# Sixteen blocks of 504 rows in three slots, with GpSimd counting the landed loads

## The chip, the cores and the metric

The kernel runs on one core of a Trainium2 chip. The metric is the device time of one execution in microseconds (us). Before the change the median of three runs is 648.08 us (648.06 to 648.1).

## The reference

x is 8192 x 64, adj is 8192 x 8192, u is 8192 x 64, all float32. With P_DROP = 0.1:

```python
keep = (u >= P_DROP).astype(x.dtype)
x_drop = x * keep / (1.0 - P_DROP)
y = x + jnp.matmul(adj, x_drop)
out = (y - mean(y)) / sqrt(var(y) + 1e-05)      # over the last axis
```

adj is 256 MiB and each of its elements is used once, for 64 products.

## The kernel before

The host lays adj out transposed, so that a load brings, for 128 inner indices on the 128 partitions, the columns of some output rows. Each of the 64 inner chunks of 128 is one product: the weights are dropped[:, chunk, :] (128 x 64), the moving operand is a strip of raw (128 x 512), and two chunks (TILES = 2, a "pair") go to the two halves of the bank acc. A full block is 512 output rows (GROUPS = 4 groups of 128) and 32 pairs. There are 15 of them, then a block of 384 rows ("next") and one of 128 rows ("final").

raw has four slots (SLOTS) of 8 pairs, 4 MiB each. SyncE (SP) issues all loads: slot s of block b as soon as PE has multiplied slot s of block b - 1 (lines 121 to 124), so up to four loads are in the queue. One load is one contiguous 4 MiB piece of DRAM, 32 KiB per partition. The 384-row block comes in five parts (line 25, lines 126 to 129), the 128-row block in seven (line 28, lines 133 to 135); these are strided in DRAM, since each partition holds a longer row. All seven final loads are issued when the first part of the 384-row block has been multiplied.

PE waits for a slot on its own DMA semaphore (line 171), multiplies 8 pairs (line 152; each float32 product shows as two matmul records and two weight loads), and after the fourth slot waits for ScalarE, which copies acc to sums (line 197). Then four small products turn sums back and add the two halves (line 160, "turn"). DVE adds x (224), takes the statistics (228, 232, 235), GpSimd raises to the power -0.5 (276), DVE normalises (241). After every second block ScalarE issues a store of 128 partitions x 2 KiB (line 203). The turn of the 384-row block is placed behind the first final piece (lines 180 to 182). The last chain is: last final product, ScalarE copy (207), one product (187), DVE, GpSimd (279), DVE (256), a 32 KiB store (142).

PE and SP loop over the blocks in hardware (Fori, lines 121 and 169); the programs of ScalarE, DVE and GpSimd are written out block by block (lines 199 and 273), as are the 384-row block and the 128-row block on PE.

## Time and profile before

| | before |
|---|---|
| median of 3 runs | 648.08 us |
| profiled execution, whole | 648.88 us |
| its span (first to last instruction) | 647.0 us |
| granted TensorE clock, mean | 0.945 |
| PE busy | 507.6 us (78%) |
| DMA moved | 274.80 MB, mean 425 GB/s |
| adj_dram loads | 60 of 4096 KB, 31.5 us from issue to landing |

The span leaves 1.88 us of the profiled execution outside. Engines: PE is the matmul, PEld its weight load, DVE VectorE, ACT ScalarE, POOL GpSimd, SP SyncE; a q behind the name is its queue of DMA issues. "DMA share" is the mean busy share of the 16 DMA engines. L152 is line 152.

### The profile page before, as it was taken

The page shows a single profiled execution, that of the slowest core. Times are in us where ns is not written, and L with a number is a line of the kernel's source. Part 1 is how long each engine was busy: PE and PEld are TensorE (multiplying, and loading weights), DVE is VectorE, ACT ScalarE, POOL GpSimd, SP SyncE. Part 2 cuts the span into 40 slices and gives each one's busy share as a digit, 9 for nine tenths or more (in the row PEclk, how much of TensorE's full clock was granted, in tenths as well). Part 3 has the DMA queues.
Part 4 walks back from the last instruction along what each step waited for, and adds up shares of the span by engine and source line. Part 5 has one row for each costly group of instructions (what it writes and reads, how often), then busy time and mean ns, then how long its engine had stood idle before and what let it go on. Part 6 is the DMA issues. An engine that isn't in the chain of part 4 may idle for free.

```text
span 647.0 us, 5290 instructions
## 1 busy us (share of the span) xinstructions
PE 507.6 (78%) x2306; PEld 172.8 (27%) x2306; DVE 48.2 (7%) x227; ACT 10.8 (2%) x18; POOL 17.8 (3%) x27
## 2 busy tenths in 40 slices
PE   0578877987887967878778787878779878688797
PEld 0122222222232322223222232322223223122245
DVE  3100101010010100101000010100101001010001
ACT  0000000000000000000000000000000000000000
POOL 0000000000000000000000000000000000000000
PEclk9988999989988998899988899889988889898899
DMA  9999999999999999999999999999999999999995
GB/s 371 436 426 436 432 427 430 431 446 421 430 430 435 438 427 432 426 439 434 427 430 432 442 425 427 438 430 438 427 432 431 428 438 427 432 438 435 418 421 229
DMA packets 11958, 274.80 MB, mean 425 GB/s; under 512 B 1457, under 2 KB 1713, under 8 KB 3121
## 3 DMA queue, kind: packets, MB, share of 16 engines
q1 hardware_dynamic: 10944, 272.90, 98.2%
q10 hardware_dynamic: 1008, 1.84, 0.7%
q8 instruction: 3, 0.05, 0.0%
q14 instruction: 3, 0.02, 0.0%
HBM read 272.63 MB, written 2.10 MB: 425 GB/s over the span
## 4 chain that ended last, share of the span: by engine, by line
DMA 76%; PE 22%; issue 1%; SPq 0%; another core or an unknown queue 0%; DVE 0%; POOL 0%; POOLq 0%; DVEq 0%
DMA raw<-adj_dram 73%; PE acc L152 21%; DMA raw<-adj_next_dram 3%; PE final_acc L152 0%; SPq L120 0%; SPq L124 0%; POOL rstd L276 0%; PE turned L160 0%; POOLq L46 0%; DVE stats L228 0%; SPq L118 0%; SPq L117 0%; DVE rows L224 0%; DVE final_normed L256 0%
## 5 line engine op out<-in xcount | busy, mean ns | idle before, releaser
L152 PE MATMUL acc<-raw,dropped 128*64 128x512 f32 (+1 forms) x2048 | 482.6, 627 | 107.0 <-DMA raw<-adj_dram 106.6
L152 PEld LDWEIGHTS acc<-raw,dropped 128*64 128x64 f32 x2048 | 149.8, 145 | 427.4 <-issue 278.1
L224 DVE TENSOR_TENSOR rows<-turned,x_sb 128x256 f32<-128x256 f32 (+1 forms) x16 | 6.7, 421 | 562.3 <-PE turned L160 562.3
L276 POOL TENSOR_TENSOR rstd<-var_eps,minus_half 128x4 f32<-128x4 f32 (+1 forms) x16 | 16.0, 1000 | 621.4 <-DVE var_eps L235 621.4
L160 PE MATMUL turned<-join,sums 128*128 128x64 f32 x126 | 17.5, 281 | 10.3 <-ACT sums L197 10.3
L160 PEld LDWEIGHTS turned<-join,sums 128*128 128x128 f32 x126 | 15.3, 191 | 23.7 <-ACT sums L197 23.5
L197 ACT COPY sums<-acc 128x512 f32<-128x512 f32 (+1 forms) x16 | 9.3, 580 | 623.7 <-PE acc L152 623.7
L241 DVE TENSOR_SCALAR normed<-rows,moments,rstd 128x64 f32<-128x64 f32 x63 | 15.5, 310 | 17.9 <-POOL rstd L276 17.9
L168 PE MATMUL final_turned<-x_sb,eye 128*128 128x64 f32 x2 | 0.7, 447 | 18.1 <-DVE dropped L217 18.1
L228 DVE BATCH_NORM_STATS2 stats<-rows 128x6 f32<-128x64 f32 x63 | 9.6, 214 | 0.6
L152 PE MATMUL final_acc<-raw,dropped 128*64 128x128 f32 x128 | 7.4, 274 | 0.0
L152 PEld LDWEIGHTS final_acc<-raw,dropped 128*64 128x64 f32 x128 | 6.9, 137 | 0.6 <-DMA raw<-adj_final_dram 0.5
L232 DVE BATCH_NORM_AGGREGATE moments<-stats 128x2 f32<-128x6 f32 x63 | 6.0, 157 | 0.6
L168 PEld LDWEIGHTS final_turned<-x_sb,eye 128*128 128x128 f32 x2 | 0.5, 310 | 18.1 <-DVE dropped L217 18.1
L217 DVE TENSOR_TENSOR dropped<-dropped,x_sb 128x4096 f32<-128x4096 f32 x1 | 4.4, 4426 | 2.7 <-DMA x_sb<-x_dram 2.7
L213 DVE TENSOR_SCALAR dropped<-dropped 128x4096 f32<-128x4096 f32 x1 | 2.3, 2294 | 8.6 <-DMA dropped<-u_dram 8.6
L235 DVE TENSOR_SCALAR var_eps<-moments 128x4 f32<-128x4 f32 (+1 forms) x16 | 2.7, 170 | 0.5
L197 ACT ACT_TABLE_LOAD x1 | 1.3, 1283 | 0.7 <-PEq L304 0.7
L187 PE MATMUL final_turned<-join,final_sums 128*128 128x64 f32 x2 | 0.4, 299 | 0.4 <-ACT final_sums L207 0.4
L279 POOL TENSOR_TENSOR final_rstd<-final_var,minus_half 128x1 f32<-128x1 f32 x1 | 0.5, 549 | 4.5 <-DVE final_var L254 4.5
L187 PEld LDWEIGHTS final_turned<-join,final_sums 128*128 128x128 f32 x2 | 0.3, 188 | 0.6 <-ACT final_sums L207 0.6
L250 DVE BATCH_NORM_STATS2 final_stats<-final_turned 128x6 f32<-128x64 f32 x1 | 0.2, 232 | 3.0 <-PE final_turned L187 3.0
(14 smaller groups left out, 2.6 us busy)
## 6 DMA issues: line engine op xcount, KB each, us to landing
raw<-adj_dram SPq DMA_DIRECT2D x60, 4096.0 KB, 31.5
raw<-adj_next_dram SPq DMA_DIRECT2D x1, 3840.0 KB, 31.1
raw<-adj_next_dram SPq DMA_DIRECT2D x1, 3072.0 KB, 27.4
raw<-adj_next_dram SPq DMA_DIRECT2D x1, 2304.0 KB, 24.5
dropped<-u_dram SPq DMA_DIRECT2D x1, 2048.0 KB, 7.9
x_sb<-x_dram SPq DMA_DIRECT2D x1, 2048.0 KB, 12.3
raw<-adj_final_dram SPq DMA_DIRECT2D x2, 1024.0 KB, 15.6
raw<-adj_next_dram SPq DMA_DIRECT2D x1, 1920.0 KB, 17.6
```

The lines of the kernel that those rows point to most:

```text
L152: last = nc.tensor.matmul(sum_bank[t * D:(t + 1) * D, 0:width], dropped[:, t * PAIRS + q, :], raw[:, s, start:start + width], start=(q == ...
L160: last = nc.tensor.matmul(turned[:, i, :], sums[:, i * P:(i + 1) * P], join[:, :], start=True, stop=True)
L168: nc.tensor.matmul(final_turned[:, 0:D], eye[:, :], x_sb[:, CHUNKS - 1, :], start=True, stop=False)
L197: nc.scalar.copy(sums[:, 0:width], acc[:, 0:width]).then_inc(sums_ready, 1)
L213: nc.vector.tensor_scalar(dropped[:, :, :], dropped[:, :, :], P_DROP, 1.0 / (1.0 - P_DROP), ALU.is_ge, ALU.mult).then_inc(drop_scaled, 1)
L217: nc.vector.tensor_tensor(dropped[:, :, :], dropped[:, :, :], x_sb[:, :, :], ALU.mult).then_inc(x_dropped, 1)
L224: nc.vector.tensor_tensor(rows[:, 0:groups, :], turned[:, 0:groups, :], x_sb[:, b * GROUPS:b * GROUPS + groups, :], ALU.add).then_inc(rows ...
L228: last = nc.vector.bn_stats(stats[:, i, :], rows[:, i, :])
L232: last = nc.vector.bn_aggr(moments[:, i, :], stats[:, i, :])
L235: nc.vector.tensor_scalar(var_eps[:, 0:groups], moments[:, 0:groups, 1], EPS, None, ALU.add).then_inc(var_ready, 1)
L241: last = nc.vector.tensor_scalar(normed[:, b % STORED * GROUPS + i, :], rows[:, i, :], moments[:, i, 0:1], rstd[:, i:i + 1], ALU.subtract, ...
L276: nc.gpsimd.tensor_tensor(rstd[:, 0:groups], var_eps[:, 0:groups], minus_half[:, 0:groups], ALU.pow).then_inc(rstd_ready, 1)
```

## The change

The output rows are cut into 16 equal blocks of 504 rows (four groups of 126, since 504 = 4 x 126) and one of 128 rows; the 384-row block is gone. The output rows of a group are now on 126 partitions.

raw has three slots of 11, 11 and 10 pairs (5.41, 5.41 and 4.92 MiB). A load is no longer one contiguous piece: adj_dram is one array per block, 126 KiB per partition, and a slot is a strip of it (44352, 44352 or 40320 B per partition). Slot 2 of block 14 and all of block 15 come in parts (PARTS: 6, 5, 6, 5, 4, 3, 2, 1 pairs). The 128-row block comes in its seven parts as before, issued when slot 0 of block 15 has been multiplied.

GpSimd waits for the DMA semaphores and adds to one semaphore, landed, by which PE counts (8 counts a block); its power operation of a block is placed among these waits. ScalarE, DVE and GpSimd loop too. The turn follows each block directly, block 15's ahead of the first final piece. The last 128 rows of x come by a load of their own (32 KiB, behind x). Stores go out from 126 partitions. The total of adj bytes is the same.

The core of the diff:

```diff
-WIDTH = 512
-GROUPS = WIDTH // P
-BLOCKS = 15
-SLOTS = 4
-PER_PIECE = PAIRS // SLOTS
-ROW = PER_PIECE * TILES * WIDTH
-NEXT_WIDTH = 384
-NEXT_GROUPS = NEXT_WIDTH // P
-NEXT = [(0, 0, 0, 10), (1, 10, 10, 18), (2, 18, 18, 24), (3, 24, 24, 29), (2, 23, 29, 32)]
+ROWS = 126
+GROUPS = 4
+WIDTH = GROUPS * ROWS
+BLOCKS = CHUNKS // GROUPS
+PAIR = TILES * WIDTH
+SLOT_PAIRS = [(0, 11), (11, 22), (22, 32)]
+SLOTS = len(SLOT_PAIRS)
+SLOT = max(q1 - q0 for q0, q1 in SLOT_PAIRS) * PAIR
+PARTS = [(0, 0, 6), (0, 6, 11), (1, 11, 17), (1, 17, 22), (2, 22, 26), (2, 26, 29), (2, 29, 31), (2, 31, 32)]
+IN_SLOT = [sum(part[0] == s for part in PARTS) for s in range(SLOTS)]
 
 
 FINAL = [(0, 8), (8, 16), (16, 22), (22, 26), (26, 29), (29, 31), (31, 32)]
@@ -30,18 +31,19 @@
 
...
-    out_dram = out.rearrange("(p c) d -> p (c d)", p=P)
+    out_dram = out[0:ROWS * CHUNKS, :].rearrange("(p g) d -> p (g d)", p=ROWS)
...
+            def load_part(b, n):
+                s, q0, q1 = PARTS[n]
+                q_slot = SLOT_PAIRS[s][0]
+                sp.dma_start(raw[:, s, (q0 - q_slot) * PAIR:(q1 - q_slot) * PAIR],
+                             adj[b, :, q0 * PAIR:q1 * PAIR]).then_inc(part_loaded[n], DMA)
+            def load_slot(b, s):
+                q0, q1 = SLOT_PAIRS[s]
+                sp.dma_start(raw[:, s, 0:(q1 - q0) * PAIR],
+                             adj[b, :, q0 * PAIR:q1 * PAIR]).then_inc(raw_loaded[s], DMA)
             sp.dma_start(dropped[:, :, :], u_dram).then_inc(u_loaded, DMA)
             sp.dma_start(x_sb[:, :, :], x_dram).then_inc(x_loaded, DMA)
+            sp.dma_start(x_final[:, :], x[ROWS * CHUNKS:N, :]).then_inc(x_final_loaded, DMA)
             for s in range(SLOTS):
-                sp.dma_start(raw[:, s, :], adj[s]).then_inc(raw_loaded[s], DMA)
-            with sp.Fori(1, BLOCKS) as b:
+                load_slot(0, s)
+            with sp.Fori(1, BLOCKS - 2) as b:
                 for s in range(SLOTS):
                     sp.wait_ge(multiplied, (b - 1) * SLOTS + s + 1)
-                    sp.dma_start(raw[:, s, :], adj[b * SLOTS + s]).then_inc(raw_loaded[s], DMA)
-            pair = TILES * NEXT_WIDTH
-            for n, (s, q_slot, q0, q1) in enumerate(NEXT):
-                sp.wait_ge(multiplied, (BLOCKS - 1) * SLOTS + s + 1)
-                sp.dma_start(raw[:, s, (q0 - q_slot) * pair:(q1 - q_slot) * pair],
-                             adj_next[:, q0 * pair:q1 * pair]).then_inc(next_loaded[n], DMA)
-            sp.wait_ge(multiplied, BLOCKS * SLOTS + 1)
+                    load_slot(b, s)
+            for s in range(SLOTS - 1):
+                sp.wait_ge(multiplied, (BLOCKS - 3) * SLOTS + s + 1)
+                load_slot(BLOCKS - 2, s)
+            sp.wait_ge(multiplied, (BLOCKS - 2) * SLOTS)
+            for n, (s, q0, q1) in enumerate(PARTS):
+                if s == SLOTS - 1:
+                    load_part(BLOCKS - 2, n)
+            for n, (s, q0, q1) in enumerate(PARTS):
+                if q0 == SLOT_PAIRS[s][0]:
+                    sp.wait_ge(multiplied, (BLOCKS - 2) * SLOTS + s + 1)
+                load_part(BLOCKS - 1, n)
+            sp.wait_ge(multiplied, (BLOCKS - 1) * SLOTS + 1)
             pair = TILES * P
             for n, (q0, q1) in enumerate(FINAL):
                 sp.dma_start(raw[:, 0, q0 * pair:q1 * pair],
                              adj_final[:, q0 * pair:q1 * pair]).then_inc(final_loaded[n], DMA)
 
+            sp.wait_ge(normed_ready, BLOCKS)
+            sp.dma_start(out_dram[:, (CHUNKS - STORE_GROUPS) * D:CHUNKS * D],
+                         normed[:, :, :]).then_inc(last_stored, DMA)
             sp.wait_ge(normed_ready, BLOCKS + 1)
-            stored = (BLOCKS - 1) * GROUPS
-            sp.dma_start(out_groups(stored, GROUPS + NEXT_GROUPS),
-                         normed[:, 0:GROUPS + NEXT_GROUPS, :]).then_inc(next_stored, DMA)
-            sp.wait_ge(normed_ready, BLOCKS + 2)
-            sp.dma_start(out_groups(CHUNKS - 1, 1), final_normed[:, :]).then_inc(final_stored, DMA)
-            sp.wait_ge(next_stored, DMA)
+            sp.dma_start(out[ROWS * CHUNKS:N, :], final_normed[:, :]).then_inc(final_stored, DMA)
+            sp.wait_ge(last_stored, DMA)
...
-            def turn(groups):
-                for i in range(groups):
-                    last = nc.tensor.matmul(turned[:, i, :], sums[:, i * P:(i + 1) * P], join[:, :],
+            pe.wait_ge(x_dropped, 1)
+            pe.wait_ge(x_final_loaded, DMA)
+            pe.wait_ge(eye_ready, 1)
+            pe.wait_ge(join_ready, 1)
+            nc.tensor.matmul(final_turned[:, 0:D], eye[:, :], x_final[:, :], start=True, stop=False)
+            with pe.Fori(0, BLOCKS) as b:
+                for n, (s, q0, q1) in enumerate(PARTS):
+                    pe.wait_ge(landed, b * len(PARTS) + n + 1)
+                    last = multiply(acc, WIDTH, s, SLOT_PAIRS[s][0], q0, q1)
+                    if q1 == SLOT_PAIRS[s][1]:
+                        last.then_inc(multiplied, 1)
+                pe.wait_ge(sums_ready, b + 1)
+                for i in range(GROUPS):
+                    last = nc.tensor.matmul(turned[0:ROWS, i, :], sums[:, i * ROWS:(i + 1) * ROWS], join[:, :],
                                             start=True, stop=True)
                 last.then_inc(block_turned, 1)
-            pe.wait_ge(x_dropped, 1)
-            pe.wait_ge(eye_ready, 1)
-            pe.wait_ge(join_ready, 1)
-            nc.tensor.matmul(final_turned[:, 0:D], eye[:, :], x_sb[:, CHUNKS - 1, :], start=True, stop=False)
-            with pe.Fori(0, BLOCKS) as b:
-                for s in range(SLOTS):
-                    pe.wait_ge(raw_loaded[s], (b + 1) * DMA)
-                    first = s * PER_PIECE
-                    multiply(acc, WIDTH, s, first, first, first + PER_PIECE).then_inc(multiplied, 1)
-                pe.wait_ge(sums_ready, b + 1)
-                turn(GROUPS)
-            for n, (s, q_slot, q0, q1) in enumerate(NEXT):
-                pe.wait_ge(next_loaded[n], DMA)
-                multiply(acc, NEXT_WIDTH, s, q_slot, q0, q1).then_inc(multiplied, 1)
             for n, (q0, q1) in enumerate(FINAL):
-                if n == 1:
-                    pe.wait_ge(sums_ready, BLOCKS + 1)
-                    turn(NEXT_GROUPS)
                 pe.wait_ge(final_loaded[n], DMA)
                 last = multiply(final_acc, P, 0, 0, q0, q1)
             last.then_inc(final_multiplied, 1)
...
+            act.sem_inc(turned_free, 1)
+            act.sem_inc(out_stored, DMA)
+            with act.Fori(0, STORES - 1) as r:
+                for k in range(STORED):
+                    take_sums(r * STORED + k)
+                act.wait_ge(normed_ready, r * STORED + STORED)
+                act.dma_start(out_dram[:, bass.ds(r * (STORE_GROUPS * D), STORE_GROUPS * D)],
+                              normed[:, :, :]).then_inc(out_stored, DMA)
...
+            with dve.Fori(0, STORES) as r:
+                for k in range(STORED):
+                    b = r * STORED + k
+                    dve.wait_ge(block_turned, b + 1)
...
+            def rsqrt(b):
+                pool.wait_ge(var_ready, b + 1)
+                nc.gpsimd.tensor_tensor(rstd[:, :], var_eps[:, :], minus_half[0:ROWS, :],
+                                        ALU.pow).then_inc(rstd_ready, 1)
+            def pass_slot(b, s):
+                pool.wait_ge(raw_loaded[s], b * DMA + DMA)
+                pool.sem_inc(landed, IN_SLOT[s])
+            def pass_part(n, loads):
+                pool.wait_ge(part_loaded[n], loads * DMA)
+                pool.sem_inc(landed, 1)
...
+            pass_slot(0, 0)
+            with pool.Fori(0, BLOCKS - 2) as b:
+                for s in range(1, SLOTS):
+                    pass_slot(b, s)
+                pass_slot(b + 1, 0)
+                rsqrt(b)
+            for s in range(1, SLOTS - 1):
+                pass_slot(BLOCKS - 2, s)
+            for n, (s, q0, q1) in enumerate(PARTS):
+                if s == SLOTS - 1:
+                    pass_part(n, 1)
+            for n, (s, q0, q1) in enumerate(PARTS):
+                pass_part(n, 2 if s == SLOTS - 1 else 1)
+                if n == 1:
+                    rsqrt(BLOCKS - 2)
+            rsqrt(BLOCKS - 1)
+            pool.wait_ge(var_ready, BLOCKS + 1)
```

## Rows read from the trace of the kernel before

**Rows 1.** Page, parts 1 to 3: engines, 40 slices, DMA queues

```profile
PE 507.6 (78%) x2306; PEld 172.8 (27%) x2306; DVE 48.2 (7%) x227; ACT 10.8 (2%) x18; POOL 17.8 (3%) x27
PEclk9988999989988998899988899889988889898899
DMA  9999999999999999999999999999999999999995
...
q1 hardware_dynamic: 10944, 272.90, 98.2%
q10 hardware_dynamic: 1008, 1.84, 0.7%
q8 instruction: 3, 0.05, 0.0%
q14 instruction: 3, 0.02, 0.0%
```

**Rows 2.** Chain that ended last: start us, us, what

```profile
131.94 8.81 PE acc L152 x32
...
140.91 29.84 DMA raw<-adj_dram
...
571.86 30.68 DMA raw<-adj_dram
```

**Rows 3.** Timeline of PE: start us, us, instructions, [idle before <-releaser]

```profile
23.25 8.83 PE L152 MATMUL acc<-raw,dropped 128*64 128x512 f32 x32 [4.50 <-DMA raw<-adj_dram]
...
102.19 7.09 PE L152 MATMUL acc<-raw,dropped 128*64 128x512 f32 x32 [0.83 <-DMA raw<-adj_dram]
112.19 8.73 PE L152 MATMUL acc<-raw,dropped 128*64 128x512 f32 x32 [2.91 <-DMA raw<-adj_dram]
...
612.05 1.10 PE L160 MATMUL turned<-join,sums 128*128 128x64 f32 x8 [0.69 <-ACT sums L197]
613.09 15.70 PE L152 MATMUL acc<-raw,dropped 128*64 128x384 f32 x96
```

**Rows 4.** The same timeline, last 13 us

```profile
634.36 1.97 PE L152 MATMUL final_acc<-raw,dropped 128*64 128x128 f32 x32
636.26 0.88 PE L160 MATMUL turned<-join,sums 128*128 128x64 f32 x6
637.07 5.46 PE L152 MATMUL final_acc<-raw,dropped 128*64 128x128 f32 x96
```

**Rows 5.** One line's instructions (L134, then L128): first and last start, time to landing

```profile
L134 SPq DMA_DIRECT2D raw<-adj_final_dram x7: 328/432/2252, 619.8 to 622.5; - x7
...
L128 SPq DMA_DIRECT2D raw<-adj_next_dram x5: 327/338/432, 580.5 to 611.8; - x5
```

**Rows 6.** DMA issues: KB each, median us from issue to landing

```profile
raw<-adj_next_dram SPq DMA_DIRECT2D x1, 1152.0 KB, 20.1
...
raw<-adj_final_dram SPq DMA_DIRECT2D x1, 128.0 KB, 19.3
```

**Rows 7.** Windows: PE, PEld, DVE, ACT, POOL busy (x), PEclk, DMA share, GB/s

```profile
638.00:640.00 2.00, 2.00 (x42) 2.00 (x40) 0.96 (x7) 0.00 (x0) 0.85 (x1) 1.00 0.55 203
640.00:642.00 2.00, 2.00 (x42) 2.00 (x38) 0.40 (x2) 0.00 (x0) 0.00 (x0) 1.00 0.39 146
```

**Rows 8.** DMA in windows 120:320, 636:638, 70:120, 642:647, 625:630: packets, MB

```profile
DMA packets 3233, 86.29 MB, mean 431 GB/s; under 512 B 359, under 2 KB 359, under 8 KB 615
...
DMA packets 260, 0.80 MB, mean 400 GB/s; under 512 B 28, under 2 KB 28, under 8 KB 260
...
q10 hardware_dynamic: 144, 0.26, 1.4%
...
q1 hardware_dynamic: 145, 0.03, 3.1%
...
q8 instruction: 1, 0.02, 1.4%
```

**Rows 9.** Timeline around 614: the row statistics of one block

```profile
613.27 0.42 DVE L224 TENSOR_TENSOR rows<-turned,x_sb 128x256 f32<-128x256 f32 x1 [35.91 <-PE turned L160]
...
615.03 1.01 POOL L276 TENSOR_TENSOR rstd<-var_eps,minus_half 128x4 f32<-128x4 f32 x1 [38.69 <-DVE var_eps L235]
```

More of the change, by code:

```diff
@@ L1 @@
 from contextlib import ExitStack
-from concourse import mybir
+from concourse import bass, mybir
 P = 128
@@ L32, with dropout_matmul_layernorm @@
 STORE_GROUPS = STORED * GROUPS
+STORES = BLOCKS // STORED
 P_DROP = 0.1
 EPS = 1e-5
-def dropout_matmul_layernorm(nc, x, u, adj, adj_next, adj_final, out):
+def dropout_matmul_layernorm(nc, x, u, adj, adj_final, out):
     fp32 = mybir.dt.float32
@@ L102, in dropout_matmul_layernorm @@
         moments_ready = semaphore("moments_ready")
+        minus_half_ready = semaphore("minus_half_ready")
         var_ready = semaphore("var_ready")
@@ L245, in _ @@
-            for b in range(BLOCKS):
-                normalise(b, GROUPS)
-            normalise(BLOCKS, NEXT_GROUPS)
+            with dve.Fori(0, STORES) as r:
+                for k in range(STORED):
+                    b = r * STORED + k
+                    dve.wait_ge(block_turned, b + 1)
+                    nc.vector.tensor_tensor(rows[:, :, :], turned[0:ROWS, 0:GROUPS, :],
+                                            x_sb[0:ROWS, bass.ds(b * GROUPS, GROUPS), :],
+                                            ALU.add).then_inc(turned_free, 1)
+                    dve.wait_ge(turned_free, b + 2)
+                    for i in range(GROUPS):
+                        last = nc.vector.bn_stats(stats[:, i, :], rows[:, i, :])
+                    last.then_inc(stats_ready, 1)
+                    dve.wait_ge(stats_ready, b + 1)
+                    dve.nop(nofuse=True)
+                    for i in range(GROUPS):
+                        last = nc.vector.bn_aggr(moments[:, i, :], stats[:, i, :])
+                    last.then_inc(moments_ready, 1)
+                    dve.wait_ge(moments_ready, b + 1)
+                    nc.vector.tensor_scalar(var_eps[:, :], moments[:, :, 1], EPS, None,
+                                            ALU.add).then_inc(var_ready, 1)
+                    dve.wait_ge(rstd_ready, b + 1)
+                    if k == 0:
+                        dve.wait_ge(out_stored, (r + 1) * DMA)
+                    for i in range(GROUPS):
+                        last = nc.vector.tensor_scalar(normed[:, k * GROUPS + i, :], rows[:, i, :],
+                                                       moments[:, i, 0:1], rstd[:, i:i + 1],
+                                                       ALU.subtract, ALU.mult)
+                    last.then_inc(normed_ready, 1)
+                    dve.wait_ge(normed_ready, b + 1)
@@ L286 @@
     from concourse.bass_utils import run_bass_kernel_spmd
-    by_group = np.asarray(adj).reshape(P, CHUNKS, P, CHUNKS).transpose(1, 2, 3, 0)
-    def by_pair(groups):
-        return groups.reshape(-1, P, TILES, PAIRS, P).transpose(1, 3, 2, 0, 4)
-    split = BLOCKS * GROUPS
-    full = by_group[:split].reshape(BLOCKS, GROUPS, P, TILES, SLOTS, PER_PIECE, P).transpose(0, 4, 2, 5, 3, 1, 6)
+    adj = np.asarray(adj)
+    split = ROWS * CHUNKS
+    full = adj[:split].reshape(ROWS, BLOCKS, GROUPS, P, TILES, PAIRS).transpose(1, 3, 5, 4, 2, 0)
+    final = adj[split:].reshape(P, P, TILES, PAIRS).transpose(1, 3, 2, 0)
     arrays = {
@@ L299 @@
         "u_dram": np.ascontiguousarray(L0_gnn_u),
-        "adj_dram": np.ascontiguousarray(full).reshape(BLOCKS * SLOTS, P, ROW),
-        "adj_next_dram": np.ascontiguousarray(by_pair(by_group[split:CHUNKS - 1])).reshape(P, CHUNKS * NEXT_WIDTH),
-        "adj_final_dram": np.ascontiguousarray(by_pair(by_group[CHUNKS - 1:])).reshape(P, CHUNKS * P),
+        "adj_dram": np.ascontiguousarray(full).reshape(BLOCKS, P, PAIRS * PAIR),
+        "adj_final_dram": np.ascontiguousarray(final).reshape(P, CHUNKS * P),
     }
```

87 lines of the change are left out of this document (26 added, 61 removed).

## The prediction

> **What bounds the kernel now.** I read the 40 slices first. The row of the DMA engines shows 9 in 39 of 40 slices, while PE is busy 78% of the span and no other engine over 7% [rows 1]. So the transfers look like the bound. The chain of waits confirms it: its repeating piece is a slot multiplied (8.81 us), then at once a load issued into that slot, which lands 29.84 us later [rows 2]. Such a load takes nearly 30 us because about three others are ahead of it. PE starts the first slot at 23.25 [rows 3], and the load of the sixtieth lands at 571.86 + 30.68 = 602.54 [rows 2], so one arrives every 579.3 / 59 = 9.82 us, and PE needs 7.1 to 8.8 us for one [rows 3]. PE waits for data in every slot; data never waits for PE, as the queue is refilled while two to three loads are still in it. The place where this could end is the tail. The last final load is issued at about 622.5 and lands 19.3 us later, at 641.8 [rows 5, 6]; PE works without a gap from 634.36 to 637.07 + 5.46 = 642.53 [rows 4]. So PE ends 0.7 us after the last landing: the two are nearly level there. From 642.53 to 647.0 runs the closing chain (4.5 us), which the change leaves as it is.
>
> The time is therefore: start of the DMA stream, bytes and costs of the transfers on the slowest engine, PE's lag behind the last landing, 4.5 us. I make the sum against the span of 647.0. The profiled execution took 648.88 with 1.88 outside the span and is 0.8 us above the median of 648.08, so I add the changes to the median.
>
> **Three slots for four.** A load of 11 pairs has 11/8 x 504/512 = 1.354 times the bytes: one arrives every 13.3 us (10 pairs: 12.1). PE takes 11/8 x 504/512 x 7.09 = 9.6 us at the full clock. After waits of 2.6 to 2.9 us the slot took 8.7 to 8.8 us in place of 7.09 [rows 3]: PE's mean granted clock was 0.945, so part of it ran at 1.2 GHz instead of 2.4. With such a loss PE needs 11.3 us, at the end of a block 1.7 us more for copy and turn (612.05 - 0.69 to 613.09) [rows 3]. When slot s comes free, 0.3 to 3 us of the next load and a whole further load of 12 us are still queued. Depth falls from near 30 us to some 13 to 15 us, and it costs nothing until PE is over 12 us late. Value 0, bound 0 on both sides.
>
> **GpSimd as counter.** Each landing now passes GpSimd. Its program is in order: behind slot 0 of block b + 1 stands the power of block b, and slots 1 and 2 queue behind that. The data for the power come when PE has ended block b (about 12 us after its last landing) and copy, turn and statistics are through, 1.7 + 2 us, and the power takes 1.01 [rows 9]; this is about 17 us after the last landing of block b, while slot 1 of block b + 1 lands 26 us after it. Margin 9 us; no load is passed late. The step itself costs each landing a few tenths at most (GpSimd's whole wait and power for one block, from the last input on, is of the order of 1 us [rows 9]), and it is hidden, since the DMA stream has 12 us of work queued when PE is late by that. The final pieces do not use the counter. Value 0, to +0.3.
>
> **A, fewer transfers.** 65 adj loads with 4 to 32 KiB rows become 56 (44 slots and 12 parts). What one costs beyond its bytes I take from small packets: 431 GB/s with 3233 packets in 200 us against 400 GB/s with 260 in 2 us [rows 8]. That is 1.0 against 8.1 packets per engine and us, 7.2% of the rate for 7.1 packets, some 10 ns each. Every transfer has 144 packets (10944 is 76 x 144, 1008 is 7 x 144) [rows 1], 9 per engine: 0.09 us. Nine fewer: **-0.8 us** (-1.0 to 0).
>
> **B, stores from 126 partitions.** 144 packets for every transfer of 128 partitions mean that the engines share evenly, 8 rows and one more packet each [rows 1]. 126 rows divide evenly over 14 engines (9 rows), not over 16. A store of 2 KiB rows takes 1.4% of 50 us, 0.70 us of each engine [rows 8]; nine rows make 0.79. Seven stores lie inside the load stream: 14 engines carry 0.6 us more, and a load has landed when the slowest has. **+0.6 us** (0 if the rows go 8 and 6, to +0.7). The last store stands behind the final loads in SP's queue and ends before the closing chain does. The Trainium skill (DMA: Bandwidth & Descriptors, section "Why a DMA increments its semaphore by 16 and not by 1") says that the number of engines is the largest up to 16 that divides the outer dimension of both sides, which is 14 for 126. The trace of before has only transfers of 128 rows and agrees as far as these go; without the rule's split the sum would be 0.6 us lower.
>
> **C, the load of x_final.** 32 KiB in 256 B rows; the store of that size took 3.1% of 5 us [rows 8], **+0.15 us** in front of the first slot (0 to +0.3).
>
> **D, instruction fetches.** Two queues moved instructions, three packets each [rows 1]. One packet took 1.4% of 5 us x 16 engines = 1.1 us of one engine [rows 8]. The straight code of the 384-row block leaves PE, and three engines' unrolled code becomes loops, so at least one fetch should go. If it lies on the engine that is last, it gives 1.1 us, otherwise nothing: **-0.4 us** (-1.1 to 0). If the longer loop body had to be fetched again each time, that would be slower; PE's loop of about the same size was run 15 times on three fetches in all, so I leave it out.
>
> **E, the tail.** Before, the last part of the 384-row block landed at 611.8 + 20.1 = 631.9 [rows 5, 6], and PE ended 10.6 us later. After, I count from the landing of block 15's last part. Its last four parts land at -7.2, -3.6, -1.2 and 0 (13.3 / 11 = 1.2 us a pair). PE takes 0.87 us a pair (7.09 / 8 x 504/512). It ends the four parts at -3.7, -1.0, +0.8, +1.6, or +2.0 with some of block 15 at the low clock after a wait of 2.7 us that its third part has. Copy and turn 1.7 us, now in front of all final pieces, then 1.97 + 5.46 = 7.4 us [rows 4]: +11.1. The last final piece lands at about +9.9, as before (641.8 - 631.9), so PE is the later one by over a us. **+0.5 us** (+0.1 to +2: the rest of the block at the low clock, as in [rows 3], adds 1.7).
>
> **F, strided rows.** The new loads are strips of 44352 or 40320 B out of rows of 126 KiB, not contiguous. Nearest rows: the strided parts of the 384-row block, 12.58 MB from 602.54 to 631.9 [rows 2, 5, 6], 428.6 GB/s. The contiguous loads made 59 x 4.194 + 7 stores of 0.26 = 249.3 MB in 579.3 us, 430.3. 0.4% apart, and that stretch had a fetch in it. **0**, to +2.6 us (0.4% of 640).
>
> Sum: -0.8 + 0.6 + 0.15 - 0.4 + 0.5 = 0.05. Forecast 648.1.
>
> **The rivals.** *Slower by the strips.* If the rate of the 384-row block is what strips cost, it applies to 16 blocks in place of one: +2.6, so 650.7; it decides from 0.2%. For it: that row, and the strips start at multiples of 4032 B, which no transfer of before did. Against it: five smaller loads and a fetch account for the 0.4% too. Chance 0.17. The Trainium skill (DMA: Bandwidth & Descriptors, "How a descriptor splits into AXI transactions") says that a read that doesn't start at a multiple of 256 B wastes beats up to there; for slots 1 and 2 this would be 2 to 4 beats in 1300, an estimate of under 1 us in all. No row of before has such a start.
>
> *Slower by PE at the end.* PE falls to the low clock in block 15, whose landings come in small parts with waits between, and stays there: +1.7 on top of E, 649.8. Against it: before, too, the last 32 us came in parts, and the clock's last two slices show 9 [rows 1], 1.00 in the windows from 638 on [rows 7]. Chance 0.11.
>
> *Faster by the late engines.* From 638 to 642 the DMA share was 0.55 and 0.39 [rows 7]: a few engines end 2 us and more after the others, and the last landing waits for them. Six fetches of about 1 us each would explain that if they fall on few engines. With most gone, the last landing comes up to 2 us earlier all along, while PE's tail allows it since its own start moves as well: 646.1. Chance 0.2.
>
> *The change doesn't do what it says*: the engines' loops or the counter hold back a load, for instance if GpSimd were over 9 us late; a few us slower. Chance 0.02.
>
> **How the numbers follow.** The forecast has 0.5: within 0.2% (1.3 us, 646.8 to 649.4, about what a measurement can tell from no change). Slower: 0.17 + 0.11 + 0.02 = 0.3. Faster: 0.2. The range 646.1 to 650.8 takes in the rivals of both sides and the bounds of A to F, but not all of them at once; the forecast's own range is 646.8 to 649.4.
>
> **What would show it.** The time between PE's starts on slot 0 of two blocks: 38.7 us if nothing changes (9.82 x 4 x 504/512), 38.8 or more for the strips. The store's packets: 126 + 14 for B, 144 for none. Instruction packets: under six for D. DMA share of 9 up to the last slice, no empty stretch, for the three slots. PE's final products should end 1.2 us after the last final landing, against 0.7 before. PE's wait for the counter in slot 1, right after the power, should be no longer than in slot 2; if it is, the counter's margin was wrong. I would be wrong mainly if the DMA rate depends on something that no row of before holds: the starting address or length of a strip.

## The result and the profile after

The changed kernel takes 646.79 us (median of 10 runs, 645.68 to 647.28) against 648.11 us (647.98 to 648.5): ratio 0.9977, 95% interval 0.9967 to 0.9987, so 0.8 to 2.1 us less. My forecast of 648.1 with an own range down to 646.8 said no change. It is a small gain, but one that the measurement can tell from none. It was run once more in a later series:

> The changed kernel once more, beside the three below on one chip. 0.9977 of before again (646.8 us) if the first result holds.

646.93 us (645.79 to 647.24), ratio 0.9975 (0.9964 to 0.9986).

The page of the changed kernel, parts 1 to 3, to be read against [rows 1]:

```profile
span 645.3 us, 5622 instructions
...
PE 514.8 (80%) x2308; PEld 176.1 (27%) x2308; DVE 48.6 (8%) x230; ACT 18.5 (3%) x24; POOL 18.0 (3%) x27
...
DMA  9999999999999999999999999999999999999995
...
q1 hardware_dynamic: 9788, 272.96, 98.3%
q10 hardware_dynamic: 980, 1.81, 0.7%
q8 instruction: 2, 0.03, 0.0%
```

The DMA row is full as before, so the bound has not moved. The packets show three of the steps (A, B and D). q1 has 9788 in place of 10944: 67 transfers of 144 and the last store of 140. q10 has 980 = 7 x 140: 126 data packets and 14 more a store, where before it was 128 and 16. q14, three instruction packets before, is gone, and q8 has two in place of three. ScalarE's busy time went from 10.8 to 18.5 us, of which part 5 of the page names the source:

```profile
L212 ACT ACT_TABLE_LOAD x7 | 9.0, 1283 | 292.2 <-PE acc L175 292.2
```

The timeline of PE, to be read against [rows 3, 4]: start us, us, instructions, and in brackets the idle time and what ended it. POOLq is GpSimd's queue, that is the counter.

```profile
39.84 9.52 PE L175 MATMUL acc<-raw,dropped 128*64 128x504 f32 x44 [1.45 <-POOLq L286]
...
142.29 1.09 PE L195 MATMUL turned<-join,sums 128*126 128x64 f32 x8 [2.03 <-ACT sums L212]
...
177.44 1.09 PE L195 MATMUL turned<-join,sums 128*126 128x64 f32 x8 [0.75 <-ACT sums L212]
...
579.42 19.66 PE L175 MATMUL acc<-raw,dropped 128*64 128x504 f32 x84 [3.94 <-POOLq L286]
...
612.25 5.29 PE L175 MATMUL acc<-raw,dropped 128*64 128x504 f32 x24 [1.95 <-POOLq L290]
...
622.99 8.92 PE L175 MATMUL acc<-raw,dropped 128*64 128x504 f32 x40 [0.33 <-POOLq L290]
632.58 1.09 PE L195 MATMUL turned<-join,sums 128*126 128x64 f32 x8 [0.68 <-ACT sums L212]
633.60 7.23 PE L175 MATMUL final_acc<-raw,dropped 128*64 128x128 f32 x128
```

Slot 1 of block 0 starts at 39.84 and slot 1 of block 14 at 579.42: 539.58 / 14 = 38.54 us a block. With the rate of before it would be 9.82 x 4 x 504/512 = 38.67, so the load stream gains 0.13 us a block, 1.8 us over these 14 blocks. The idle time ahead of the turn is 2.03 us in one block and 0.75 in the next: ScalarE loads its table again after every pass of its loop. The issues of the last part of block 15 and of the final pieces, against [rows 5, 6]:

```profile
L126 SPq DMA_DIRECT2D raw<-adj_dram x12: 327/432/440, 563.3 to 600.4; - x12
...
L158 SPq DMA_DIRECT2D raw<-adj_final_dram x7: 328/433/9643, 610.3 to 615.6; - x7
```

and, from the view of DMA issues (that of 600 to 601 us first, then of the whole span), KB and us to landing:

```profile
raw<-adj_dram SPq DMA_DIRECT2D x1, 504.0 KB, 29.8
...
raw<-adj_final_dram SPq DMA_DIRECT2D x1, 128.0 KB, 24.6
```

Block 15's last part lands at 600.4 + 29.8 = 630.2, before it was 631.9: the stream is 1.7 us earlier, which is the whole difference of the spans (647.0 to 645.3). The two profiled executions overstate it a little: that of the kernel before (648.88) lies 0.8 us above its median, that of the changed kernel (647.05) 0.3 us. By the medians the gain is 1.3 us. The last final piece lands at 640.2, and PE ends at 633.60 + 7.23 = 640.83. From 630.2 to there it is 10.6 us, as before. So the tail neither cost nor gave anything in the sum. Two questions follow: why the tail was not 0.5 us longer, and why the stream gained 1.3 us where the prediction's steps A to D made 0.45.

### The profile page after: what moved, and what is told of

It is laid out like the page before. It is cut to its first block, busy times and chain, and to the rows that moved or that the text cites. A ratio compares the mean times of both kernels' runs of the same rounds, so it can differ in the third digit from the quotient of the medians.

```text
span 645.3 us, 5622 instructions
## 1 busy us (share of the span) xinstructions
PE 514.8 (80%) x2308; PEld 176.1 (27%) x2308; DVE 48.6 (8%) x230; ACT 18.5 (3%) x24; POOL 18.0 (3%) x27
## 3 DMA queue, kind: packets, MB, share of 16 engines
q1 hardware_dynamic: 9788, 272.96, 98.3%
## 4 chain that ended last, share of the span: by engine, by line
DMA 70%; PE 27%; issue 1%; SPq 0%; DVE 0%; POOL 0%; POOLq 0%; ACT 0%; DVEq 0%
DMA raw<-adj_dram 70%; PE acc L175 27%; SPq L131 0%; PE turned L195 0%; POOL rstd L281 0%; DVE stats L247 0%; POOLq L48 0%; ACT sums L212 0%; DVE rows L242 0%; SPq L136 0%; SPq L135 0%; SPq L134 0%; DVE moments L252 0%; POOLq L286 0%; DVE final_normed L274 0%
## 5 line engine op out<-in xcount | busy, mean ns | idle before, releaser
L175 PE MATMUL acc<-raw,dropped 128*64 128x504 f32 x2048 | 488.9, 637 | 87.6 <-POOLq L286 84.5
L175 PEld LDWEIGHTS acc<-raw,dropped 128*64 128x64 f32 x2048 | 152.8, 148 | 411.9 <-issue 292.6
L242 DVE TENSOR_TENSOR rows<-turned,x_sb 126x256 f32<-126x256 f32 x16 | 6.8, 424 | 552.1 <-PE turned L195 552.1
L195 PE MATMUL turned<-join,sums 128*126 128x64 f32 x128 | 17.8, 283 | 20.9 <-ACT sums L212 20.9
L281 POOL TENSOR_TENSOR rstd<-var_eps,minus_half 126x4 f32<-126x4 f32 x16 | 16.2, 1011 | 618.4 <-DVE var_eps L255 439.5
L195 PEld LDWEIGHTS turned<-join,sums 128*126 128x126 f32 x128 | 15.6, 192 | 34.8 <-ACT sums L212 34.8
L212 ACT COPY sums<-acc 128x504 f32<-128x504 f32 x16 | 9.2, 578 | 322.1 <-PE acc L175 322.0
L261 DVE TENSOR_SCALAR normed<-rows,moments,rstd 126x64 f32<-126x64 f32 x64 | 15.7, 310 | 23.9 <-POOL rstd L281 23.9
L247 DVE BATCH_NORM_STATS2 stats<-rows 126x6 f32<-126x64 f32 x64 | 9.7, 214 | 0.5
L252 DVE BATCH_NORM_AGGREGATE moments<-stats 126x2 f32<-126x6 f32 x64 | 6.1, 157 | 1.7
```

The costliest lines, as they stand in the source:

```text
L175: last = nc.tensor.matmul(sum_bank[t * D:(t + 1) * D, 0:width], dropped[:, t * PAIRS + q, :], raw[:, s, start:start + width], start=(q == ...
L195: last = nc.tensor.matmul(turned[0:ROWS, i, :], sums[:, i * ROWS:(i + 1) * ROWS], join[:, :], start=True, stop=True)
L212: nc.scalar.copy(sums[:, :], acc[:, 0:WIDTH]).then_inc(sums_ready, 1)
L242: nc.vector.tensor_tensor(rows[:, :, :], turned[0:ROWS, 0:GROUPS, :], x_sb[0:ROWS, bass.ds(b * GROUPS, GROUPS), :], ALU.add).then_inc(turn ...
L247: last = nc.vector.bn_stats(stats[:, i, :], rows[:, i, :])
L252: last = nc.vector.bn_aggr(moments[:, i, :], stats[:, i, :])
```

## The experiments

Times are medians; each series has its own runs of the kernel before beside it (648.11 to 648.29), and "over the changed kernel" is against 646.79 or 646.93.

**1. More transfers, same bytes.**

```diff
             def load_slot(b, s):
                 q0, q1 = SLOT_PAIRS[s]
-                sp.dma_start(raw[:, s, 0:(q1 - q0) * PAIR],
-                             adj[b, :, q0 * PAIR:q1 * PAIR]).then_inc(raw_loaded[s], DMA)
+                for a0, a1 in ((q0, q0 + 5), (q0 + 5, q1)):
+                    sp.dma_start(raw[:, s, (a0 - q0) * PAIR:(a1 - q0) * PAIR],
+                                 adj[b, :, a0 * PAIR:a1 * PAIR]).then_inc(raw_loaded[s], DMA)
...
-                pool.wait_ge(raw_loaded[s], b * DMA + DMA)
+                pool.wait_ge(raw_loaded[s], b * (2 * DMA) + 2 * DMA)
```

> The changed kernel, each of its 44 slot loads issued as two transfers (5 pairs and the rest) on one semaphore; bytes, slots and waits as before. Theory 'transfers': 44 more, at the 0.09 us of my prediction +4 us, at the 0.18 us that the whole gain would need +8 us over the changed kernel. Theory 'fetches' or 'strips are read faster': under 1 us.

650.34 us (649.83 to 650.67), ratio 1.0033 (1.0021 to 1.0045). Its page, part 3:

```profile
q1 hardware_dynamic: 16124, 272.96, 98.5%
```

6336 packets more are 44 x 144, with the same 272.96 MB. 650.34 - 646.79 = 3.55 us, or 0.081 us a transfer (9 packets on each engine, 9 ns a packet). The prediction's 0.09 from two windows of [rows 8] holds for transfers split in this way; the 0.18 that would explain the whole gain by nine transfers is out.

**2. Three slots alone, in the kernel before.** Loads contiguous, 512 columns.

```diff
-SLOTS = 4
-PER_PIECE = PAIRS // SLOTS
-ROW = PER_PIECE * TILES * WIDTH
+SLOT_PAIRS = [(0, 11), (11, 22), (22, 32)]
+SLOTS = 3
+ROW = 11 * TILES * WIDTH
...
-NEXT = [(0, 0, 0, 10), (1, 10, 10, 18), (2, 18, 18, 24), (3, 24, 24, 29), (2, 23, 29, 32)]
+NEXT = [(0, 0, 0, 10), (1, 10, 10, 18), (2, 18, 18, 24), (2, 18, 24, 29), (2, 18, 29, 32)]
```

> The kernel before with three slots of 11, 11 and 10 pairs at 512 columns, each load contiguous, 45 loads in place of 60, everything else as before. Theory 'transfers' at 0.09 us each: -1.4 us; at 0.13 to 0.18 us: -2 to -2.7 us. Theories 'fetches' and 'strips': no change. If the smaller depth of the queue costs anything, it is slower than before.

646.95 us (646.76 to 648.23), ratio 0.9987 (0.9978 to 0.9996). -1.2 us by the medians for 15 transfers, again 0.08 each; the ratio, which goes by the means, makes it -0.9, since three of the eleven runs lie near 648. This one edit gives most of what the whole change gives; the rest of the change must come out near zero in the sum.

**3. Four slots in the changed kernel.** The reverse of 2, with 71 adj loads in place of 56.

```diff
-SLOT_PAIRS = [(0, 11), (11, 22), (22, 32)]
+SLOT_PAIRS = [(0, 8), (8, 16), (16, 24), (24, 32)]
...
-SLOT = max(q1 - q0 for q0, q1 in SLOT_PAIRS) * PAIR
-PARTS = [(0, 0, 6), (0, 6, 11), (1, 11, 17), (1, 17, 22), (2, 22, 26), (2, 26, 29), (2, 29, 31), (2, 31, 32)]
+SLOT = CHUNKS * P
+PARTS = [(0, 0, 8), (1, 8, 16), (2, 16, 20), (2, 20, 24), (3, 24, 27), (3, 27, 29), (3, 29, 31), (3, 31, 32)]
```

> The changed kernel with four slots of 8 pairs (58 full slots and 9 parts, 67 adj loads with the blocks of 504 rows against 56). At 0.08 us a transfer, as the two runs on the transfer count gave, this gives back 15 transfers (58 + 10 - ... counted as 71 to 56 at most): +0.9 to +1.2 us over the changed kernel, so 647.7 to 648.0. If the three slots gain or lose by something else than the count, it is off this by over 0.5 us.

648.75 us (647.83 to 649.12), ratio 1.0006 (0.9997 to 1.0015). The count in my expectation was muddled; 71 - 56 = 15 it is. It costs 1.8 us and not 1.2, 0.12 a transfer. The direction and most of the size are the count's; 0.6 us is more than 0.08 a transfer explains. None of it lies in the tail: in its trace the last part of block 15 lands at 631.8 and PE ends at 642.4, 10.6 us later as in the changed kernel. PE's timeline shows a block in which no store is issued:

```profile
207.16 6.98 PE L175 MATMUL acc<-raw,dropped 128*64 128x504 f32 x32 [2.41 <-POOLq L286]
...
245.40 6.98 PE L175 MATMUL acc<-raw,dropped 128*64 128x504 f32 x32 [0.89 <-POOLq L286]
```

245.40 - 207.16 = 38.24 us for 504 rows in four loads. It is compared below with the two main kernels.

**4. Stores from 126 partitions, in the kernel before.**

```diff
-                    act.dma_start(out_groups((b + 1 - STORED) * GROUPS, STORE_GROUPS),
-                                  normed[:, :, :]).then_inc(out_stored, DMA)
+                    act.dma_start(out_groups((b + 1 - STORED) * GROUPS, STORE_GROUPS)[0:126],
+                                  normed[0:126, :, :]).then_inc(out_stored, DMA)
```

> The kernel before, whose seven ScalarE stores send 126 of their 128 partitions (the last two rows of each group are left out of the output). My prediction (14 engines carry nine rows, the slowest engine sets the stream): 140 packets a store and +0.6 us over before. Theory 'relief' (the late engines are the two that are spared): faster than before by up to 4 us. If neither decides: within 0.2 us.

648.66 us (648.38 to 648.97), ratio 1.0009 (1.0000 to 1.0018), 0.5 us slower although fewer bytes move; the interval just touches no change. The page of this kernel:

```profile
q10 hardware_dynamic: 980, 1.81, 0.7%
```

7 x 140 packets again.

**5. The same cost taken away from the changed kernel.**

```diff
-                act.dma_start(out_dram[:, bass.ds(r * (STORE_GROUPS * D), STORE_GROUPS * D)],
-                              normed[:, :, :]).then_inc(out_stored, DMA)
+                for p0, p1 in ((0, 112), (112, ROWS)):
+                    act.dma_start(out_dram[p0:p1, bass.ds(r * (STORE_GROUPS * D), STORE_GROUPS * D)],
+                                  normed[p0:p1, :, :]).then_inc(out_stored, DMA)
```

> The changed kernel, each of ScalarE's seven stores split in two, 112 partitions (7 rows on each of 16 engines) and 14. If the 14 engines with nine rows cost 0.5 to 0.6 us, as in the run with 126 partitions in the kernel before, a busiest engine now carries 7 + 1 rows: the gain is 0.5 less 7 transfers at 0.08, so 0 to 0.5 us faster. If the nine rows cost nothing here, it is up to 0.6 us slower.

646.55 us (645.95 to 646.93), ratio 0.9973, 0.4 us below the changed kernel of the same series (646.93), against an expected 0 to 0.5. Here q10 has 1092 packets in place of 980, 16 more a store. Each single difference is within the intervals; that 4 and 5 have opposite signs and near equal size makes the sharing over 14 engines likely. The intervals between landings, used below, show it more sharply: they give a store's cost to the stream as 0.70 us in the changed kernel and 0.63 in this one.

**6. The three loops written out again.** Of ScalarE, DVE and GpSimd, in the changed kernel:

```diff
-            with act.Fori(0, STORES - 1) as r:
+            for r in range(STORES - 1):
...
-            with dve.Fori(0, STORES) as r:
+            for r in range(STORES):
...
-            with pool.Fori(0, BLOCKS - 2) as b:
+            for b in range(BLOCKS - 2):
```

> The changed kernel with the loops of ScalarE, DVE and GpSimd written out again (PE and SP keep theirs). The changed kernel moved 2 instruction packets in place of 6. Theory 'fetches' (the gain of 1.3 us is the instruction packets that are gone, each some 1 us of one DMA engine): the packets of the second instruction queue come back and the time goes back by 1 us or more, to about 0.999 to 1.000 of before. Theory 'transfers' (the gain is from fewer, longer loads): time stays at 0.997 to 0.998 of before. ScalarE's repeated table loads should go in both cases, with no effect on the time.

647.4 us (647.21 to 647.58), ratio 0.9988 (0.9979 to 0.9997): +0.5 to +0.6 over the changed kernel. Its page:

```profile
q8 instruction: 2, 0.03, 0.0%
q14 instruction: 3, 0.02, 0.0%
```

**7. ScalarE's loop alone written out.**

```diff
-            with act.Fori(0, STORES - 1) as r:
+            for r in range(STORES - 1):
```

> The changed kernel with ScalarE's loop alone written out. The 7 table loads (1.28 us each, which delay the turn of every second block from 0.75 to 2.03 us) become one. They lie beside queued loads, so no gain: within 0.2 us of the changed kernel. ScalarE's code is short; if the 0.5 us that all three unrolled engines cost were the table loads' doing the sign would be the other way.

647.03 us (645.73 to 647.4), ratio 0.9979, the same as the changed kernel, with one table load in place of seven:

```profile
L212 ACT ACT_TABLE_LOAD x1 | 1.3, 1283 | 0.9 <-ACTq L214 0.9
```

and no q14 row in its page. So the six extra table loads cost nothing where they lie, and of the 0.5 us of 6 some 0.4 (647.4 - 647.03) is left for the code of DVE and GpSimd. It fits the fetches, three packets and 0.02 MB: in the trace of 6, two of the packets fall at 493 us, and the two loads around them take 0.5 us longer than in the other blocks with a store.

**8. PE's block 15 written out behind its loop.**

```diff
-            with pe.Fori(0, BLOCKS) as b:
+            with pe.Fori(0, BLOCKS - 1) as b:
+                products(b)
+                turn(b)
+            products(BLOCKS - 1)
             for n, (q0, q1) in enumerate(FINAL):
+                if n == 0:
+                    turn(BLOCKS - 1)
```

> The changed kernel with PE's block 15 written out behind a loop of 15 blocks, in the same order of work. It brings back one block of straight code on PE. Theory 'fetches': one or more packets of PE's instruction queue come back (3 or 4 in place of 2) and the time rises by 0.3 to 1.1 us. If fetches cost nothing: within 0.2 us of the changed kernel.

647.15 us (646.77 to 647.38), ratio 0.9982 (0.9973 to 0.9991). q8 has three packets again; the difference of 0.2 to 0.4 us to the two series of the changed kernel is within the scatter. In the trace the third packet falls at 622 us, and a load that lands right behind it is 0.1 us late. So this fetch costs the stream far less than the 1.1 us that its packet takes.

**9. Strips or contiguous slots.** Each slot has its own array in DRAM:

```diff
-                             adj[b, :, q0 * PAIR:q1 * PAIR]).then_inc(raw_loaded[s], DMA)
+                             adj[s][b, :, :]).then_inc(raw_loaded[s], DMA)
```

> The changed kernel with each slot contiguous in DRAM (three arrays in place of strips of one, same bytes, same transfers). My rival 'strips cost 0.4%': 2.6 us faster than the changed kernel. Theory 'strips are read faster than the contiguous 4 MiB of before': over 0.5 us slower. If the layout is nothing: within 0.3 us.

647.03 us (645.89 to 647.36) beside 646.93: the layout is nothing. This run doesn't test where a row starts: the rows of a contiguous slot are 44352 or 40320 B long, so most of them begin off a multiple of 256 B too.

**10. The order of the tail, in the changed kernel.** As 8, with the turn behind the first final piece:

```diff
             for n, (q0, q1) in enumerate(FINAL):
-                if n == 0:
+                if n == 1:
                     turn(BLOCKS - 1)
```

> The kernel above (PE's block 15 written out) with the turn of block 15 behind the first final piece, as the kernel before had it. PE then does not wait 0.68 us for ScalarE's copy. In the changed kernel PE ends 0.6 us after the last landing, so it should end up to 0.7 earlier but no earlier than 0.25 us after that landing: 0.3 to 0.5 us faster than the kernel above. If PE does not set the end, no difference.

647.45 us (646.98 to 647.62), 0.3 us slower than 8 and not 0.3 to 0.5 faster. PE's timeline of this kernel:

```profile
623.12 8.91 PE L175 MATMUL acc<-raw,dropped 128*64 128x504 f32 x40 [0.33 <-POOLq L298]
632.89 1.97 PE L175 MATMUL final_acc<-raw,dropped 128*64 128x128 f32 x32 [0.86 <-DMA raw<-adj_final_dram]
634.79 1.09 PE L196 MATMUL turned<-join,sums 128*126 128x64 f32 x8
635.81 5.46 PE L175 MATMUL final_acc<-raw,dropped 128*64 128x128 f32 x96
```

PE is free at 632.03 and waits 0.86 us for the first piece; then come turn and products, 8.4 us, to 641.27. With the turn in front, about half of copy and turn (1.7 us) lies in that wait, and the final products run on without a break.

**11. The order of the tail, in the kernel before.**

```diff
-                if n == 1:
+                if n == 0:
                     pe.wait_ge(sums_ready, BLOCKS + 1)
                     turn(NEXT_GROUPS)
```

> The kernel before with the turn of the 384-row block ahead of the first final piece in place of behind it, nothing else. Before, PE waited 0.5 us for that piece and then had 1.97 + 0.88 + 5.46 us of work. My prediction's step (copy and turn in front cost their full 1.7 us less what PE is early) makes it slower by about 0.6 us. The reading of the changed kernel (the copy falls into a wait that is there anyway, and the final products run on without the turn between them) makes it equal to before or up to 0.3 us faster.

648.76 us (648.63 to 648.91), ratio 1.0010 (1.0001 to 1.0019): 0.6 us slower, as my prediction's way of costing it says. Its PE timeline:

```profile
628.62 5.38 PE L152 MATMUL acc<-raw,dropped 128*64 128x384 f32 x32 [0.51 <-DMA raw<-adj_next_dram]
634.58 0.88 PE L160 MATMUL turned<-join,sums 128*128 128x64 f32 x6 [0.58 <-ACT sums L197]
635.39 7.21 PE L152 MATMUL final_acc<-raw,dropped 128*64 128x128 f32 x128
```

Here PE is free only at 634.0, when the first final piece has just landed or is about to, so the wait for ScalarE's copy is bare. The same order has opposite signs in the two kernels; what differs is when PE ends the block ahead: 634.48 - 631.9 = 2.6 us after the last part in the kernel before (parts of 5 and 3 pairs), 631.91 - 630.2 = 1.7 us in the changed one (3, 2 and 1).

**12. Two slots.** To see where the queue's depth begins to matter:

```diff
-SLOT_PAIRS = [(0, 11), (11, 22), (22, 32)]
+SLOT_PAIRS = [(0, 16), (16, 32)]
...
-PARTS = [(0, 0, 6), (0, 6, 11), (1, 11, 17), (1, 17, 22), (2, 22, 26), (2, 26, 29), (2, 29, 31), (2, 31, 32)]
+PARTS = [(0, 0, 8), (0, 8, 16), (1, 16, 22), (1, 22, 26), (1, 26, 29), (1, 29, 31), (1, 31, 32)]
```

> The changed kernel with two slots of 16 pairs (7.88 MiB a load, 29 full slots and 12 parts: 41 adj loads in place of 56, not counting the seven final pieces). Theory 'transfers' at 0.08 to 0.12 us each: 1.2 to 1.8 us faster than the changed kernel, 645.1 to 645.7 us. Rival 'depth': with one whole load and the rest of another queued (19.3 us a load, PE 14 to 16 us for it and 1.7 for the turn) the stream runs dry at block ends, and it is slower by several us.

664.75 us (663.44 to 668.7), ratio 1.0267 (1.0242 to 1.0292). The window from 100 to 300 us, columns as in [rows 7], of this kernel:

```profile
100.00:300.00 200.00, 163.66 (x688) 55.12 (x686) 12.81 (x70) 5.46 (x7) 5.07 (x5) 0.88 0.99 420
```

and of the changed kernel, with its last 15 us for the section below:

```profile
100.00:300.00 200.00, 164.65 (x696) 55.04 (x698) 15.38 (x84) 7.16 (x9) 6.06 (x6) 0.90 1.01 435
630.00:645.00 15.00, 10.59 (x148) 8.61 (x144) 3.48 (x18) 0.84 (x2) 1.55 (x2) 1.00 0.58 230
```

A load of 8.26 MB takes 19.2 us at 430 GB/s and lands 23.8 us after its issue (median): only 4 to 5 us of the load ahead are left when it is issued. The stream loses 18 us over the run, though it hardly looks empty (0.99 against 1.01). The rival I dismissed for three slots is real one step further: here the queue is too shallow. How the stream loses time while 4 to 5 us of work are still queued is not shown.

**13. Fewer stored bytes in the load stream.** Storing after every fourth or eighth block (the third run also splits the store as in 5): the last store runs behind the loads, so more of the output leaves the stream.

```diff
-STORED = 2
+STORED = 8
```

> The changed kernel storing after every fourth block (3 stores of 504 KB in the load stream and one after it, in place of 7 of 252 KB and one). In the stream 1.55 MB in place of 1.81 MB, 4 transfers fewer: by bytes on 14 engines -0.7 us, by transfers -0.3. Theory 'bytes and sharing': 0.7 to 1.0 us faster than the changed kernel. Theory 'only the count of transfers': 0.3 us.

> The changed kernel storing twice (one store of 1008 KB in the stream, one after it). In the stream 1.03 MB in place of 1.81: -2.0 us by bytes on 14 engines, -0.5 by 6 transfers: 2.0 to 2.5 us faster by 'bytes and sharing', 0.5 by 'count'. Rival: the last store, 2.7 us on an engine, is issued at 638 behind the final loads (last landing 640.2) and ends about 643, just before the 32 KiB store is issued; if that is late, up to 1 us is given back.

> The kernel above with its one store in the stream split into 112 and 14 partitions. The nine rows of 8 KiB on an engine become 7 + 1: -0.3 us, and one transfer more, +0.1: 0.1 to 0.3 us faster than the kernel above, which is within the scatter. If splitting gains nothing, the same.

Four: 646.19 us (645.79 to 647.38), 0.6 to 0.7 below the changed kernel. Eight: 644.91 us (644.77 to 645.05), ratio 0.9951 (0.9937 to 0.9964), 1.9 to 2.0 below. Eight with 112 and 14 partitions: 644.65 us (644.63 to 644.94), ratio 0.9947 (0.9933 to 0.9960). The theory of the count alone allowed 0.3 and 0.5 us; bytes and their sharing allowed 0.7 to 1.0 and 2.0 to 2.5. The last store, now 1008 KB in place of 252, is not late. DMA queues of the last kernel:

```profile
q1 hardware_dynamic: 9788, 273.73, 99.0%
q10 hardware_dynamic: 156, 1.03, 0.4%
```

0.78 MB have moved from q10, beside the loads, to q1 behind them. These are the fastest versions I have, 3.5 us under the kernel before.

## Why the prediction was wrong, by its steps

| step | forecast | by the experiments' times | by the landings |
|---|---|---|---|
| A, fewer transfers | -0.8 us | 9 x 0.08 = -0.7 (exp. 1, 2); -1.1 by exp. 3's 0.12 | -1.5 |
| B, stores on 14 engines | +0.6 | +0.5, and -0.4 when taken away (4, 5) | +0.6 |
| C, x_final | +0.15 | not tried | 0 to +0.2 |
| D, instruction fetches | -0.4 | -0.5 (6) | -0.7 here, -0.3 against exp. 11 |
| E, the tail | +0.5 | | 0: 10.6 us before and after |
| F, strips | 0 | 0 (9) | 0 |
| sum | +0.05 | the change: -1.3 (0.8 to 2.1 less) | -1.6, of 1.7 in these two traces |

**How the last column is read.** PE waits for nearly every load, so the time between two of its starts on a slot is the time between two landings. First a block in which no store is issued, then one with a store, then one with a store and a packet of q14. Kernel before:

```profile
170.79 7.09 PE L152 MATMUL acc<-raw,dropped 128*64 128x512 f32 x32 [2.62 <-DMA raw<-adj_dram]
...
210.26 7.09 PE L152 MATMUL acc<-raw,dropped 128*64 128x512 f32 x32 [0.94 <-DMA raw<-adj_dram]
...
249.11 8.54 PE L152 MATMUL acc<-raw,dropped 128*64 128x512 f32 x32 [2.63 <-DMA raw<-adj_dram]
...
484.09 7.09 PE L152 MATMUL acc<-raw,dropped 128*64 128x512 f32 x32 [1.17 <-DMA raw<-adj_dram]
...
524.28 8.78 PE L152 MATMUL acc<-raw,dropped 128*64 128x512 f32 x32 [2.63 <-DMA raw<-adj_dram]
```

Changed kernel:

```profile
129.89 10.37 PE L175 MATMUL acc<-raw,dropped 128*64 128x504 f32 x40 [2.68 <-POOLq L286]
...
168.02 8.67 PE L175 MATMUL acc<-raw,dropped 128*64 128x504 f32 x40 [2.39 <-POOLq L286]
...
206.85 8.67 PE L175 MATMUL acc<-raw,dropped 128*64 128x504 f32 x40 [0.98 <-POOLq L286]
```

**Two steps failed: E, and the size of A.** They account for most of the 1.3 us between 648.1 and 646.79. E is 0.5 us of it; the rest lies in the load stream, above all in A.

**E charged the new order with 0.5 us, and the tail showed none.** Its parts were: PE ends block 15 at +1.6, or +2.0 with a stretch at the low clock; it ended at +1.7. Copy and turn 1.7: measured 1.69. Final products 7.4, taken as the sum of the two pieces of [rows 4]; run on without the turn between them they took 7.23. So I took the dear value twice, 0.3 and 0.2 us. The stretch at the low clock did not come: the third part's wait was 1.95 us and not 2.7, the granted clock from 600 to 632 us is 1.00, and so it is from 630 to 645 us (shown under 12), the 2.4 GHz level. The rival "PE falls in block 15" did not happen. The overlap itself was in the sum. The finer parts bring PE to the end of the block 0.9 us earlier than before, into a wait for the first final piece (exp. 10), and that pays for the copy in front. Exp. 11 shows the same order without the finer parts: 0.6 us slower.

**A was priced too low.** A block without a store takes 249.11 - 210.26 = 38.85 us before, which is 38.24 for 504 rows, and 168.02 - 129.89 = 38.13 after. That is 0.11 us for one load fewer, 1.6 us over blocks 0 to 13. The finer parts of the last two blocks give back 0.1, so A is -1.5 in place of -0.8. My step counted nine transfers net at one price. It set the many small parts at the end against the large slots; in the landings a cut in a slot of the last blocks costs 0.06 us, a slot fewer in the stream gives 0.11. That it is the number of slots, and not the strips, the width, the loops or the counter, is seen in exp. 3: with all of these and four slots a block takes the same 38.24 us as before. Why a slot is worth 0.11 here and 0.08 in exp. 2 stays open.

**B held.** With a store the block takes 210.26 - 170.79 = 39.47 us before and 206.85 - 168.02 = 38.83 after, so a store costs the stream 0.62 and 0.70 us; seven make +0.6. The Trainium skill (DMA: Bandwidth & Descriptors, "Why a DMA increments its semaphore by 16 and not by 1") says that a transfer uses the largest number of engines up to 16 that divides the outer dimension, 14 for 126. The trace agrees: 980 = 7 x 140, 126 data packets and 14 more a store.

**D had the right sign and a wrong unit.** I priced a fetch by one packet's time on one engine, 1.1 us, and weighted it by chance. The block with the q14 packet (at 499 us) takes 524.28 - 484.09 = 40.19 us before, 0.7 more than the other block with a store, though the packet takes 0.3 us of one engine; in the trace of exp. 11 the same packet costs 0.3. PE's packet of 1.1 us costs from 0.1 us or less (at 628 us before, at 622 in exp. 8) to its whole length. At 49 us in the changed kernel the slot of 10 pairs lands 13.1 us after the one ahead of it, elsewhere 11.9. Which engines the packets lie on was not seen.

**C and the counter.** The first slot is 1.48 MB larger than before, 3.4 us at the rate of the stream; PE starts on it at 26.71 in place of 23.25, 3.5 us later. That leaves about nothing for C in this trace, and 0.2 us against the trace of exp. 11. The counter was not tried by itself, but the chain shows its price: where PE waits, it starts 0.1 us after the landing (79.04 to 79.14) in place of 0.05 (131.89 to 131.94), and that is hidden behind the queue.

**The rivals.** Slower by the strips: excluded by 9 and by the 38.24 us of 3. The Trainium skill (same page, "How a descriptor splits into AXI transactions") says that a read that does not start at a multiple of 256 B costs extra beats. My estimate from it was under 1 us. No such cost shows: in exp. 2 every row starts at such a multiple, and a block without a store takes 170.40 - 131.61 = 38.79 us, 38.18 for 504 rows, against 38.13 with the odd starts. Faster by the late engines (646.1): the time went that way, but the gain was not made at the end. From the last part of the block to the last final landing it is 640.2 - 630.2 = 10.0 us after and 641.8 - 631.9 = 9.9 before, with the same bytes; had the late engines caught up there, it would be shorter. The gain had been made block by block before.

**The range.** 646.1 to 650.8 holds 646.79; the forecast's own range (from 646.8) just does not. The point and the sign were wrong because half a microsecond in the tail was charged that was not there and 0.7 us too little was credited to A; with six small terms of both signs, either is enough to turn the sign. PE ended 0.6 us after the last landing (640.83 to 640.2) where the prediction's sign for E was 1.2. **What stays open.** The packet of q14 cost 0.7 us in one trace of before and 0.3 in another. That would account for the 0.4 us by which the two traces (1.7) exceed the medians (1.3), but for the runs without a trace it is not shown. Why two of the ten runs lie at 645.7 and the others at 646.7 to 647.3 I do not know.

## What to carry to other kernels

When the DMA row is full, cost every edit in what it adds to the busiest DMA engine: bytes, 0.08 to 0.12 us a transfer (as measured here for loads of 2.5 to 5.7 MB), rows that do not divide by 16, instruction packets. Then read the result from the time between landings, in stretches with and without a store: there a tenth of a microsecond a block shows plainly, while the runs of one kernel scatter by over 1 us. More can come from moving bytes behind the last load (2 us here, for one constant), and more can be lost by too shallow a queue (18 us). In a tail, set the time at which an engine is free beside the time at which its next data land, and take each piece at what it measured in the nearest row and not at its dear end: the same order cost 0.6 us in one kernel and gave 0.3 in the other.

## What the runs showed of the hardware that I had not expected

- ScalarE loads its table again on each pass of its loop: 7 loads of 1.283 us where the written-out program has one, and it delays the turn of every second block from 0.75 to 2.03 us.
- Two slots of 7.88 MiB lose 15 GB/s (420 against 435 from 100 to 300 us) while the DMA share still reads 0.99.
- A store over 14 engines is slower for the whole stream (+0.5 us for seven stores) although it carries 1.6% fewer bytes.
- 0.02 MB of instruction packets go with about 0.5 us (exp. 6). A packet of 0.3 us of one engine made two loads 0.7 us late in one execution and 0.3 in another.
- Away from stores and fetches, loads of the same size land at intervals that are equal within 0.02 us (PE's starts at 219.97, 229.69, 239.40 and 249.11 us before), so the stream's costs can be read one by one.
